# An eight-core audio tower kernel with another instruction order in its front and tail, and three reciprocal roots computed on ScalarE

## The chip, the cores and the metric

The kernel runs on the 8 cores of one Trainium2 chip. Each core computes one of the 8 sequences by itself; nothing is exchanged. The time is the device time of the slowest core, in microseconds (us), and every comparison is between runs on the same chip.

## What is computed

Per sequence, `x` is 750 tokens of 128 features. The output has 748 tokens, since a max over three neighbouring tokens comes in the middle. Everything is in float32.

```python
# 1: convolutional token block
h = silu(conv1(x)); h = silu(conv3(h)); h = conv1(h)
y = layer_norm(h + x) * g + b                          # LayerNorm 1
y = layer_norm(gelu(y @ ff1) @ ff2 + y) * g + b        # LayerNorm 2
h = max over 3 neighbouring tokens of y
# 2: linear attention with decay, 8 heads of 16
n = layernorm(h)                                       # LayerNorm 3
q, k, v = n @ qkv; q = (elu(q)+1)/4; k = elu(k)+1
L = clip(cumsum(log(0.9 + 0.1*sigmoid(n @ decay))))
o = causal sum of (q*exp(L)) (k*exp(-L)) v / the same without v
o = o @ out_w + out_b
h = h + o * rsqrt(mean(o*o) + 1e-8) * scale            # rms norm
# 3: gated mixture of experts, 2 groups of 4
f = layer_norm(h) * g + b                              # last norm
comb, cnt = top 2 of the 4 experts of the better group
return h + swiglu(f @ shared_in) @ shared_out + cnt @ bias
         + sum_e comb[:, e] * (swiglu(f @ expert_in) @ expert_out[e])
```

## The kernel before

A sequence is cut into two chunks of up to 384 tokens (3 tiles of 128), numbered 0 and 1. Each chunk goes through the same list of 41 steps, `STEPS`: `compress conv ln1 y ff1 ln2 z pool ln3 hn v qk ktm cum`, the attention steps `s0` to `t2` (`s` scores, `n` numerators and state, `t` the turn to token-major), `at out res f gate h0..h3 shared cnt`, and `e0..e5` (the experts: two half tiles for each of 3 tiles). Below, `ln3.1` is the step `ln3` of chunk 1. Each engine has a generator `steps(c)` for each chunk that yields after each step, and a string in `ORDERS` says which generator it resumes next: 0, 1, or `w` for a third one that prepares weights. So each engine has a fixed instruction order, and semaphores alone tie the engines together. Chunk 1 trails chunk 0 so that one fills the other's waits.

TensorE (PE) also runs dummy matmuls on a tile `busy` (line 355): `keep_busy(c, name)` puts `FILLS[c][name]` of them ahead of a step. Their result is never read. They wait for nothing, and the one that follows them in PE's queue has to wait for them.

A norm takes four engines. PE puts the centred values into a PSUM bank (L387, L393, L470, L590). ScalarE (ACT) squares each tile and sums it over the features (L692, L767: a square and a read of its accumulator per tile). GpSimd (POOL) raises the 128x3 sums to the power -0.5 (`ALU.pow`: L315 for LayerNorms 1 to 3, L319 for the rms norm, L322 for the last norm). VectorE (DVE) multiplies (L913, L1018, L1034), PE transposes back (L376). The last norm's variance comes from DVE's statistics (L1022, L1025, L1029) instead of squares.

ACT holds one table of functions at a time. `preload_act_table_set` loads one by hand; where a function is not in the table that the compiler takes to be loaded, it adds a load ahead of the instruction. By hand: Silu at the start, Gelu in `conv.1` (L708), `natural_log_exp_and_others` at the end of `ln3` of both chunks (L725), Silu again in `gate` of both (L778). The compiler added one, L777, ahead of the Exp of `gate.1`.

Weights are loaded by DMA: `w_first` from ACT's queue, the rest from SyncE's (SP's), then two small bias tables that wait for POOL to have cleared `brow_s` and `bexp_s` (`padded`), then 1.5 MB `split_staged`. That one is split into two fp32r parts in 8 pieces, `w_hi` by DVE (L901) and `w_lo` by POOL (L306). `h0.0` waits for all of these. In the front, DVE clears `busy`, casts it (L824), which releases PE's first fill, and clears the pads; PE folds two weight products (L360, L362).

In the tail, the products of `e0, e2, e4` are scaled and added by DVE (L1107, alternating between `held` and `acc_odd`), those of `e1, e3` (and `e5` of chunk 0) by ACT (L811) and POOL (L335 to L341). `e5.1`, the last of all, goes to DVE too: four scaled adds and one sum (L1114), then the last output DMA.

## Time and profile before

| | |
|---|---|
| time, median of 3 runs | 105.63 us (105.59 to 105.86) |
| the profiled execution | 105.87 us |
| its span on the slowest core (5), first to last instruction | 103.7 us |
| spans of the 8 cores | 102.4 to 103.7 us |
| granted TensorE clock, mean per core | 0.994 to 1.000 |
| busy PE, DVE, ACT, POOL | 95.3, 63.1, 47.2, 35.2 us |
| fills on PE (L355) | 130, of 667 matmul instructions |

The profiled execution is 2.17 us longer than its span and 0.24 us above the median. PE is busy for 92% of the span, but some of that is fills, so its busy share says little about slack: a fill may stand where PE would have waited. What limits a stretch is read from what PE's next real matmul waits for.

### The profile page before, as it was taken

What the parts mean: (1) busy time and instruction counts of PE and PEld (TensorE: products, weight loads), DVE (VectorE), ACT (ScalarE), POOL (GpSimd) and SP (SyncE); (2) the same over time, 40 slices, a digit from 0 to 9 for tenths busy, and PEclk for the clock granted to TensorE, in tenths of its full rate; (3) what the DMA queues carried; (4) which work ended last, traced back from release to release, by engine and by line L of the source; (5) the groups of instructions that cost most, each with busy time, mean ns of one, the idle gap of its engine ahead of it and who ended that gap; (6) DMA issues with size and microseconds to landing.
All of it is one profiled execution on the core that took longest, in us unless ns stands there. A gap on an engine that the chain in (4) does not pass through costs nothing.

```text
span 103.7 us, 1850 instructions; the slowest of 8 cores (102.4 to 103.7 us)
## 1 busy us (share of the span) xinstructions
PE 95.3 (92%) x667; PEld 77.5 (75%) x667; DVE 63.1 (61%) x208; ACT 47.2 (46%) x138; POOL 35.2 (34%) x54
## 2 busy tenths in 40 slices
PE   1999998999979999999969899999999999999960
PEld 1946757978968864879934489999899998878730
DVE  5731049785226879488769953994774399270471
ACT  4023547704948356474230147474139954417400
POOL 7100020430630019303771211333213095706970
PEclk9999999999999999999999999999999999999999
DMA  2979910000000000000000000000000000000011
GB/s 45 263 180 298 303 57 9 0 0 0 0 0 3 6 0 0 0 0 0 6 0 0 0 0 6 0 0 0 0 3 0 0 6 25 0 25 0 0 50 47
DMA packets 1749, 3.46 MB, mean 33 GB/s; under 512 B 205, under 2 KB 1483, under 8 KB 1613
## 3 DMA queue, kind: packets, MB, share of 16 engines
q1 hardware_dynamic: 1597, 3.25, 12.0%
q10 hardware_dynamic: 144, 0.11, 0.3%
...
q14 instruction: 3, 0.02, 0.1%
...
## 4 chain that ended last, share of the span: by engine, by line
PE 83%; ACT 7%; DVE 7%; issue 1%
PE PS L355 14%; PE PS L530 6%; PE PS L669 5%; PE PS L671 5%; PE PS L670 5%; PE PS L624 3%; PE PS L551 3%; PE PS L625 3%; PE PS L629 3%; PE PS L643 3%; PE PS L496 2%; PE PS L376 2%; PE PS L387 2%; PE PS L570 2%; PE PS L393 2%; PE PS L409 2%
## 5 line engine op out<-in xcount | busy, mean ns | idle before, releaser
L355 PE MATMUL PS<-busy 128*128 128x256 f32 x130 | 24.2, 317 | 2.2 <-DVE busy L824 2.2
L355 PEld LDWEIGHTS PS<-busy 128*128 128x128 f32 x130 | 19.2, 207 | 4.4 <-DVE busy L824 2.2
L315 POOL TENSOR_TENSOR rstd<-var,weights 128x3 f32<-128x3 f32 x6 | 5.3, 891 | 30.0 <-ACT squares L692 30.0
L306 POOL TENSOR_TENSOR w_lo<-split_staged,w_hi 128x384 fp32r<-128x384 f32 x8 | 8.0, 1007 | 7.0 <-DVE w_hi L901 7.0
L811 ACT ACTIVATE scores<-PS,comb 128x128 f32<-128x128 f32 x20 | 5.7, 370 | 8.9 <-PE PS L671 8.9
L913 DVE TENSOR_TENSOR normed<-PS,rstd 128x384 f32<-128x384 f32 x6 | 3.3, 556 | 10.4 <-POOL rstd L315 10.4
L669 PE MATMUL PS<-w_hi,h_hi 128*128 128x512 f32 x24 | 9.5, 396 | 0.0
L671 PE MATMUL PS<-w_hi,h_lo 128*128 128x512 f32 x24 | 9.5, 395 | 0.0
L670 PE MATMUL PS<-w_lo,h_hi 128*128 128x512 f32 x24 | 9.5, 394 | 0.0
L530 PE MATMUL PS<-q_own,k 64*128 64x512 f32 x24 | 8.2, 639 | 1.2 <-DVE scores L980 1.2
L1107 DVE SCALAR_TENSOR_TENSOR held<-PS,comb,held 128x128 f32<-128x128 f32 x14 | 4.9, 347 | 7.3 <-PE PS L671 7.3
L980 DVE TENSOR_TENSOR scores<-PS,weights 128x512 f32<-128x512 f32 x12 | 7.7, 683 | 0.9 <-PE PS L530 0.9
L692 ACT ACTIVATE squares<-PS 128x130 f32<-128x130 f32 x18 | 4.8, 274 | 4.1 <-PE PS L393 2.1
L759 ACT ACTIVATE num<-PS 128x256 f32<-128x256 f32 x6 | 2.3, 378 | 7.5 <-PE PS L551 7.5
L624 PE MATMUL PS<-f_hi,w_hi 128*128 128x384 f32 x16 | 5.6, 349 | 0.0
L335 POOL TENSOR_TENSOR scores<-scores 128x256 f32<-128x256 f32 x5 | 3.7, 738 | 5.0 <-ACT scores L811 5.0
L625 PE MATMUL PS<-f_hi,w_lo 128*128 128x384 f32 x16 | 5.4, 336 | 0.0
L671 PEld LDWEIGHTS PS<-w_hi,h_lo 128*128 128x128 f32 x24 | 4.5, 187 | 1.1
L530 PEld LDWEIGHTS PS<-q_own,k 64*128 64x128 f32 x24 | 2.8, 184 | 3.3 <-issue 2.6
L669 PEld LDWEIGHTS PS<-w_hi,h_hi 128*128 128x128 f32 x24 | 4.5, 188 | 1.0 <-ACT scores L811 0.2
L670 PEld LDWEIGHTS PS<-w_lo,h_hi 128*128 128x128 f32 x24 | 4.5, 188 | 0.8
L1107 DVE SCALAR_TENSOR_TENSOR acc_odd<-PS,comb,acc_odd 128x128 f32<-128x128 f32 x14 | 4.8, 343 | 0.0
...
## 6 DMA issues: line engine op xcount, KB each, us to landing
...
```

The source lines that it names most:

```text
L306: TT(w_lo[:, cols], staged[:, cols], w_hi[:, cols].bitcast(F32), ALU.subtract).then_inc(w_low, 1)
L315: TT(rstd[c][:, :], var[c][:, :], w("halfneg"), ALU.pow).then_inc(s["rstd_ready"], 1)
L355: mm(PS[:, CB * c + FREE_BANK[name], 0:BUSY], busy[:, 0:D], busy[:, :], start=True, stop=True)
L530: mm(PS[:, B + 2 + r, :].rearrange("p (a n) -> p a n", a=GH), k[c][rows, tile(j)], q_own[c][rows, :, tile(j)], start=True, stop=True, tile ...
L624: mm(dst, part(name, 0, lo, hi), f_hi[c][:, :], start=True, stop=False)
L625: mm(dst, part(name, 1, lo, hi), f_hi[c][:, :], start=False, stop=False)
L669: mm(dst, hi, part("expert_out", 0, *cols), start=hh == 0, stop=False)
L670: mm(dst, hi, part("expert_out", 1, *cols), start=False, stop=False)
L671: last = mm(dst, lo, part("expert_out", 0, *cols), start=False, stop=hh == 1)
L811: last = A(prod[c][k % 2][:, e, :], bank(c, 1, e * D, (e + 1) * D), ACT.Identity, scale=comb[c][:, j, 1, e:e + 1])
L980: V.tensor_tensor(sm[c][j % 2][:, b, :, :], src, causal, ALU.mult).then_inc(s["masked"], 1)
L1107: V.scalar_tensor_tensor(dst, src, comb[c][:, j, half, e:e + 1], dst, ALU.mult, ALU.add).then_inc(s["acc"], 1)
```

## The change

1. **Front.** POOL waits for `busy` to be cast before it clears `brow_s`, and takes over the clearing of `h`, `vd`, `second` and `ones2_f` from DVE. PE's fold moves from `conv.0` into its own `w` step, behind the convolution, and `residual` of `conv.0` ahead of it. DVE's weight preparation is cut into more `w` steps, and the small clearings go into them.
2. **Orders.** All four `ORDERS` strings and all `FILLS` are new. There are 152 fills in place of 130: 14 and 14 ahead of everything, 72 and 62 up to `s0.0`, 13 and 23 from there to `gate.0`, 31 and 53 behind it.
3. **Roots.** In `ln3`, `out` and `f` of both chunks, ACT computes exp(-ln(v)/2), two ACTIVATEs of 128x3 (`root`), and POOL's pow at these places is gone. The log/exp table is loaded by hand once, ahead of the squares of `ln3.0`.
4. **Tail.** The last unit `e5.1` is computed in two halves of 256 columns into two PSUM banks. DVE first adds `acc_odd` to `held` and then adds the four experts to `held` one behind the other.

The diff, cut to these:

```diff
-    PE="00011000100110100010100100010110001010001111101010011001101000111101101110101111",
-    ACT="00011000110010100001000110010101000101011101100100101101011000110111111010110111",
+    PE="00w101010010100100010100100010110001010101110110010011001110000111101101111010111",
+    ACT="00101001100010100010001100010110010011001110110001010011110001011111001111010111",
...
-    dict(compress=14, conv=3, ln1=3, ff1=3, ln2=3, z=18, hn=4, v=1, ktm=7, out=5, gate=1, cnt=3, e0=2, e1=5, e2=1, e3=1),
-    dict(conv=2, ln1=3, ff1=4, ln2=12, z=3, pool=6, cum=1, s0=6, out=5, f=6, gate=6, h0=1, e4=1),
+    dict(compress=14, y=4, ff1=1, ln2=3, z=2, pool=1, ln3=1, hn=10, v=4, ktm=4, cum=5, s0=3, f=17, gate=5, cnt=20, e1=4),
+    dict(conv=2, y=18, ff1=1, ln2=1, z=2, cum=1, out=4, f=8, gate=7, h0=2, e5=8),
...
+            MS = nc.gpsimd.memset
+            pool.wait_ge(busy_ready, 2)
+            MS(brow_s[:, :], 0.0).then_inc(padded, 1)
+            MS(bexp_s[:, :], 0.0).then_inc(padded, 1)
+            for c in range(2):
+                MS(h[c][:, POOLED[c]:WIDE], 0.0).then_inc(pads, 1)
+            for c in range(2):
+                MS(vd[c][:, :, :, HE:HP], 0.0).then_inc(pads, 1)
...
-                    if name in ("ln1", "ln2", "ln3"):
+                    if name in ("ln1", "ln2"):
                         pool.wait_ge(s["var_ready"], int(name[2]))
                         TT(rstd[c][:, :], var[c][:, :], w("halfneg"), ALU.pow).then_inc(s["rstd_ready"], 1)
-                    if name == "res":
-
-                        pool.wait_ge(s["var_ready"], 4)
-                        TT(rrms[c][:, :], ss[c][:, :], w("halfneg"), ALU.pow).then_inc(s["rstd_ready"], 1)
-                    if name == "f":
-                        pool.wait_ge(s["var_ready"], 5)
-                        TT(f_rstd[c][:, :], f_ve[c][:, :], w("halfneg"), ALU.pow).then_inc(s["rstd_ready"], 1)
...
+                def root(n, dst, src):
+                    act.wait_ge(s["var_ready"], n)
+                    A(lnv[c][:, :], src[c][:, :], ACT.Ln).then_inc(s["log_step"], 1)
+                    act.wait_ge(s["log_step"], n - 2)
+                    A(dst[c][:, :], lnv[c][:, :], ACT.Exp, scale=-0.5).then_inc(s["rstd_ready"], 1)
...
+                if c == 0:
+                    nc.scalar.preload_act_table_set("natural_log_exp_and_others")
                 square(2, NC1)
+                root(3, rstd, var)
                 act.wait_ge(s["pe_htm"], 1)
                 A(held[c][:, :, :], tiled(bank(c, 0, 0, WIDE)), ACT.Identity).then_inc(s["held_ready"], 1)
-                nc.scalar.preload_act_table_set("natural_log_exp_and_others")
...
                 last.then_inc(s["var_ready"], 1)
+                root(4, rrms, ss)
                 yield "out"
                 yield "res"
+                root(5, f_rstd, f_ve)
                 act.wait_ge(s["pe_f"], 1)
...
+                    if last_unit(c, n):
+                        dve.wait_ge(s["acc"], done)
+                        V.tensor_tensor(held[c][:, j, :], held[c][:, j, :], acc[c][:, j, :], ALU.add).then_inc(s["acc"], 1)
+                        done += 1
+                        for e in range(EG):
+                            dve.wait_ge(s["pe_exp"], n + 1 + e // 2)
+                            dve.wait_ge(s["acc"], done)
+                            if e == EG - 1:
+                                dve.wait_ge(s["chunk_done"], TILES - 1)
+                            V.scalar_tensor_tensor(held[c][:, j, :], bank(c, 1 + e // 2, e % 2 * D, (e % 2 + 1) * D),
+                                                   comb[c][:, j, half, e:e + 1], held[c][:, j, :], ALU.mult,
+                                                   ALU.add).then_inc(s["chunk_done"] if e == EG - 1 else s["acc"], 1)
+                            done += 1
```

**Front, PE.** Before: fills (L355 on `busy`), the compress products of chunk 0 (L409, L410), the fold (L360, L362), the convolution (L425, L427), the residual (L387), the expansion of `ln1.0` (L393), then chunk 1.

```order
L355 MATMUL PS<-busy 128x256 x14
L409 MATMUL PS<-x,weights 64x384
L410 MATMUL PS<-x,weights 64x385
L355 MATMUL PS<-busy 128x256 x3
L360 MATMUL PS<-weights 65x128 x2
L362 MATMUL PS<-weights,twice 4x128
L425 MATMUL PS<-conv_in,weights 64x192 x2
L427 MATMUL PS<-conv_in,weights 64x192 x2
L387 MATMUL PS<-weights,x 128x130 x3
L355 MATMUL PS<-busy 128x256 x3
L393 MATMUL PS<-weights,conv_out 128x130 x3
```

And now (L360 is the fill, L417 and L418 compress, L395 the residual, L430 and L432 the convolution, L367 and L369 the fold, L401 the expansion):

```order
L360 MATMUL PS<-busy 128x256 x14
L417 MATMUL PS<-x,weights 64x384
L418 MATMUL PS<-x,weights 64x385
L395 MATMUL PS<-weights,x 128x130 x3
L430 MATMUL PS<-conv_in,weights 64x192 x2
L432 MATMUL PS<-conv_in,weights 64x192 x2
L367 MATMUL PS<-weights 65x128 x2
L369 MATMUL PS<-weights,twice 4x128
L417 MATMUL PS<-x,weights 64x366
L418 MATMUL PS<-x,weights 64x366
L401 MATMUL PS<-weights,conv_out 128x130 x3
```

Chunk 1's compress products stand ahead of `ln1.0`, and nothing but the residual stands between chunk 0's compress products and its convolution.

**From `out.0` to `f.0`, PE.** Before: bias (L399) and projection (L590) of `out.0`, scores of chunk 1 (L530), its state and numerators (L545, L551), and the transpose of the normed chunk 0 (L376, `f.0`).

```order
L399 MATMUL PS<-brow_r,ones 128x390
L590 MATMUL PS<-weights,at_cm 128x128 x3
L355 MATMUL PS<-busy 128x256 x6
L530 MATMUL PS<-q_own,k 128x512 x4
L545 MATMUL PS<-vd,k_tm 128x136
L551 MATMUL PS<-scores,vd 32x128 x8
L530 MATMUL PS<-q_own,k 128x512 x2
L545 MATMUL PS<-vd,k_tm 128x136
L551 MATMUL PS<-scores,vd 32x128 x8
L376 MATMUL PS<-weights,f_normed 128x128 x3
```

And now (L407 bias, L593 projection, L533 scores, L548 and L554 state and numerators, L565 and L573 turn, L384 the transpose of `f.0`); the first scores product stands ahead of the first row shown:

```order
L407 MATMUL PS<-brow_r,ones 128x390
L593 MATMUL PS<-weights,at_cm 128x128 x3
L533 MATMUL PS<-q_own,k 128x512 x2
L548 MATMUL PS<-vd,k_tm 128x136
L554 MATMUL PS<-scores,vd 32x128 x8
L533 MATMUL PS<-q_own,k 128x512 x2
L548 MATMUL PS<-vd,k_tm 128x136
L554 MATMUL PS<-scores,vd 32x128 x8
L565 MATMUL PS<-state,q 128x136
L573 MATMUL PS<-weights,num 128x68 x2
L360 MATMUL PS<-busy 128x256 x17
L384 MATMUL PS<-weights,f_normed 128x128 x3
```

All three scores of chunk 1 and the turn `t0.1` stand ahead of `f.0`, and its fills went from none to 17.

**From `at.1` to `gate.1`, ACT.** Before: the attention output of chunk 1 (L763), squares (L767), counts and shared sums of chunk 0 (L799, L802), the products of `e1.0` (L811), `f.1` (L773), the Exp of `gate.1` (L777).

```order
L763 ACTIVATE at_cm<-PS 128x384
L767 ACTIVATE squares,ss<-PS 128x130 x3
L799 ACTIVATE counts_cm<-PS 128x384
L802 ACTIVATE acc_odd<-PS 128x384
L811 ACTIVATE scores<-PS,comb 128x128 x4
L773 ACTIVATE f<-PS,weights 128x384
L777 ACT_TABLE_LOAD
L777 ACTIVATE rt_1<-rt_1 128x24
L778 ACT_TABLE_LOAD
```

And now (L778 the attention output, L782 squares, L698 and L700 the root's Ln and Exp, L816 counts, L819 shared sums, L790 `f.1`):

```order
L778 ACTIVATE at_cm<-PS 128x384
L782 ACTIVATE squares,ss<-PS 128x130 x3
L698 ACT_TABLE_LOAD
L698 ACTIVATE ln_var<-ss 128x3
L700 ACT_TABLE_LOAD
L700 ACTIVATE rrms<-ln_var 128x3
L816 ACTIVATE counts_cm<-PS 128x384
L819 ACTIVATE acc_odd<-PS 128x384
L698 ACT_TABLE_LOAD
L698 ACTIVATE ln_var<-f_ve 128x3
L700 ACT_TABLE_LOAD
L700 ACTIVATE f_rstd<-ln_var 128x3
```

Four table loads stand there, one ahead of each Ln and each Exp of the two roots of chunk 1; L777's is gone.

## Rows read from the trace of the kernel before

**Rows 1.** The page: busy time by engine; granted clock by slice.

```profile
PE 95.3 (92%) x667; PEld 77.5 (75%) x667; DVE 63.1 (61%) x208; ACT 47.2 (46%) x138; POOL 35.2 (34%) x54
...
PEclk9999999999999999999999999999999999999999
```

**Rows 2.** Timeline, 0 to 30 us: start, length, engine, line, idle before.

```profile
0.74 1.11 POOL L294 MEMSET brow_s<- 128x1218 f32 x1 [0.29 <-POOLq L1201]
...
1.17 0.97 DVE L824 CAST busy<-scores 128x256 fp32r<-128x256 f32 x1
...
2.19 3.36 PE L355 MATMUL PS<-busy 128*128 128x256 f32 x14 [2.19 <-DVE busy L824]
...
10.79 0.88 PE L393 MATMUL PS<-weights,conv_out 65*128 65x130 f32 x6
...
16.16 0.30 DVE L875 CAST picked<-pick 128x256 fp32r<-128x256 f32 x1
...
16.68 0.85 ACT L715 ACTIVATE ff_hidden<-PS,weights 64x192 f32<-64x192 f32 x2
...
19.30 2.39 PE L355 MATMUL PS<-busy 128*128 128x256 f32 x18
```

**Rows 3.** Timeline, 23 to 30 us: LayerNorm 3 of chunk 0 to v.0.

```profile
23.95 0.56 DVE L940 TENSOR_TENSOR h<-max,z 128x382 f32<-128x382 f32 x1
...
25.63 0.28 ACT L692 ACTIVATE squares<-PS 128x130 f32<-128x130 f32 x1 [0.68 <-PE PS L470]
...
26.72 0.85 POOL L315 TENSOR_TENSOR rstd<-var,weights 128x3 f32<-128x3 f32 x1 [5.18 <-ACT squares L692]
...
27.04 1.28 ACT L725 ACT_TABLE_LOAD   x1
...
27.60 0.56 DVE L913 TENSOR_TENSOR normed<-PS,rstd 128x384 f32<-128x384 f32 x1 [2.82 <-POOL rstd L315]
...
28.33 0.28 ACT L692 ACTIVATE squares<-PS 128x130 f32<-128x130 f32 x1
...
29.11 0.50 ACT L728 ACTIVATE n<-PS 128x384 f32<-128x384 f32 x1
...
29.66 0.96 PE L487 MATMUL PS<-weights,n 128*128 128x136 f32 x6 [0.53 <-ACT n L728]
```

**Rows 4.** Timeline, 30 to 33 us: small Exp and Ln on ACT.

```profile
30.66 0.19 ACT L732 ACTIVATE lam<-PS 128x24 f32<-128x24 f32 x1 [1.05 <-PE PS L487]
...
32.02 0.30 ACT L742 ACTIVATE logl<-lam,weights 128x24 f32<-128x24 f32 x1
```

**Rows 5.** Timeline, 49 to 63 us: from at.0 to h0.0.

```profile
49.74 0.53 PE L582 MATMUL PS<-weights,at 128*128 128x128 f32 x3
...
54.42 1.63 PE L530 MATMUL PS<-q_own,k 64*128 64x512 f32 x4 [0.87 <-DVE scores L980]
...
56.49 0.17 DVE L1029 TENSOR_SCALAR f_ve<-f_mv 128x3 f32<-128x3 f32 x1
...
62.62 0.45 PE L624 MATMUL PS<-f_hi,w_hi 128*128 128x384 f32 x1
```

**Rows 6.** Timeline, 71 to 80 us: the two norms of chunk 1, to h0.1.

```profile
71.44 0.21 ACT L767 ACTIVATION_READ_ACCUMULATOR squares<-PS 128x1 f32 x1
...
74.40 0.17 DVE L1029 TENSOR_SCALAR f_ve<-f_mv 128x3 f32<-128x3 f32 x1
...
77.78 0.67 ACT L773 ACTIVATE f<-PS,weights 128x384 f32<-128x384 f32 x1
...
79.40 0.34 PE L624 MATMUL PS<-f_hi,w_hi 128*128 128x384 f32 x1
```

**Rows 7.** Timeline, 98 us to the end.

```profile
98.74 0.35 DVE L1107 SCALAR_TENSOR_TENSOR held<-PS,comb,held 128x128 f32<-128x128 f32 x1 [1.79 <-PE PS L671]
...
99.71 0.40 PE L671 MATMUL PS<-w_hi,h_lo 128*128 128x512 f32 x1
...
101.30 0.29 DVE L1114 TENSOR_TENSOR held<-held,acc_odd 128x128 f32<-128x128 f32 x1
```

More of the change, by code:

```diff
@@ L355, in keep_busy, with weights @@
                     mm(PS[:, CB * c + FREE_BANK[name], 0:BUSY], busy[:, 0:D], busy[:, :], start=True, stop=True)
-            def fold():
+            def weights():
+                pe.wait_ge(w_next, 16)
+                pe.wait_ge(made, MADE)
                 for n, name in enumerate(("expand_in", "ff2_in")):
@@ L363, in fold @@
                 last.then_inc(folded_pe, 1)
+                yield "fold"
             pe.wait_ge(busy_ready, 2)
@@ L413, in steps @@
                 keep_busy(c, "conv")
-                if c == 0:
-                    pe.wait_ge(w_next, 16)
-                    pe.wait_ge(made, MADE)
-                    fold()
+                pe.wait_ge(w_next, 16)
+                pe.wait_ge(made, MADE)
                 pe.wait_ge(pads, PADS)
-                if c:
-                    residual(xs[c], c, 2)
+                residual(xs[c], c, 2)
                 pe.wait_ge(s["h1_ready"], 2 - c)
@@ L664, in steps @@
                         pe.wait_ge(s["prod_ready"], act_products(c, n - 2))
[L665 to L672 removed]
+                    pieces = [(half, half * BANK, (half + 1) * BANK)]
+                    if last_unit(c, n):
+                        pieces = [(1, BANK, BANK + BANK // 2), (2, BANK + BANK // 2, 2 * BANK)]
+                    for b, lo_col, hi_col in pieces:
+                        dst = PS[:, B + b, 0:hi_col - lo_col]
+                        for hh in range(2):
+                            cols = hh * EXP * D + lo_col, hh * EXP * D + hi_col
+                            hi, lo = h_hi[c][hh][:, tile(j)], h_lo[c][hh][:, tile(j)]
+                            mm(dst, hi, part("expert_out", 0, *cols), start=hh == 0, stop=False)
+                            mm(dst, hi, part("expert_out", 1, *cols), start=False, stop=False)
+                            last = mm(dst, lo, part("expert_out", 0, *cols), start=False, stop=hh == 1)
+                        last.then_inc(s["pe_exp"], 1)
                     yield f"e{n}"
[L675 removed]
+            walk("PE", steps, weights)
         @block.scalar
@@ L840, in _ @@
                 MS(g[c][HALF:HALF + 1, :], 1.0).then_inc(pads, 1)
-                MS(h[c][:, POOLED[c]:WIDE], 0.0).then_inc(pads, 1)
-                MS(vd[c][:, :, :, HE:HP], 0.0).then_inc(pads, 1)
-            MS(h2[1][0:HALF, FRONT[1]:WIDE], 0.0).then_inc(pads, 1)
-            V.memset(second[:, :], -1.0).then_inc(b_split, 1)
-            V.memset(ones2_f[:, :], 1.0)
-            dve.wait_ge(b_split, 1)
-            dve.wait_ge(padded, 6)
-            V.memset(second[0:EXP + 1, 0:1], 0.0)
-            V.memset(second[0:1, 1:2], 0.0)
-            for n in range(2):
-                one = n * (EXP + 1) + EXP
-                for c in range(2):
-                    last = V.memset(cnt9[c][:, :, one:one + 1], 1.0)
-            last.then_inc(b_split, 1)
             dve.wait_ge(w_first, 16)
@@ L860, in _ @@
             V.tensor_scalar(w("center", 0, D), w("ident"), 1.0 / D, None, ALU.subtract).then_inc(made, 1)
-            dve.wait_ge(folded_pe, 1)
-            lo = WCOLS["expand"][0]
-            V.tensor_copy(W[0:HALF + 1, lo:lo + 2 * NC1].rearrange("p (a n) -> p a n", a=2)[:, :, 0:D],
-                          PS[0:HALF + 1, BANKS - 1, 0:2 * D].rearrange("p (a n) -> p a n", a=2)).then_inc(folded, 1)
             def elu_biases():
                 dve.wait_ge(padded, 6)
+                dve.wait_ge(b_split, 1)
+                MS(second[0:EXP + 1, 0:1], 0.0)
+                MS(second[0:1, 1:2], 0.0)
+                for n in range(2):
+                    one = n * (EXP + 1) + EXP
+                    for c in range(2):
+                        last = MS(cnt9[c][:, :, one:one + 1], 1.0)
+                last.then_inc(b_split, 1)
                 V.tensor_scalar_add(elu_s[0:4, :], PS[0:4, BANKS - 1, 2 * D:3 * D], 1.0).then_inc(padded, 1)
@@ L895, in weights @@
             def weights():
+                dve.wait_ge(folded_pe, 1)
+                lo = WCOLS["expand"][0]
+                V.tensor_copy(W[0:HALF + 1, lo:lo + 2 * NC1].rearrange("p (a n) -> p a n", a=2)[:, :, 0:D],
+                              PS[0:HALF + 1, BANKS - 1, 0:2 * D].rearrange("p (a n) -> p a n", a=2)).then_inc(folded, 1)
+                yield "folded"
                 elu_biases()
+                yield "elu rows"
                 split_biases()
+                yield "bias rows"
                 dve.wait_ge(w_staged, 16)
```

48 lines of the change are left out of this document (18 added, 30 removed).

## The prediction

> **What bounds the kernel now.** I read the spans and clocks of the cores first: all 8 lie within 1.3 us, and the granted clock is at the upper of its two levels, 2.4 GHz, in every slice [rows 1]. So no stretch pays for a fallen clock, and 22 more fills can't gain by lifting it. Then the busy times: PE has 92% of the span, ACT 46%, POOL 34% [rows 1]. PE's share counts 130 fills, so the order of time decides, engine by engine: which real matmul waits, and for whom. The timelines show three kinds of stretch. In the front, up to v.0 at 29.66 us, PE and its fills wait on the chain of the norms: squares on ACT, pow on POOL, product on DVE [rows 2, 3]. From 30 to 62 us PE and DVE hand over scores and masks, and PE is hardly idle. From 80 us on PE runs back to back, to its last matmul [rows 7]. The change touches the first, a piece of the second (at.0 to h0.0), the seam between second and third (the norms of chunk 1), and the last 3 us.
>
> **The front.** *Start.* PE's first fill waits for the cast of `busy`, 0.97 us beside POOL's clearing of `brow_s` (0.74 to 1.85 us); a cast of the same 128x256 took 0.30 us later, with POOL idle [rows 2]. POOL now comes behind the cast. Between 0 (the first cast is slow by itself) and 0.67 us, I take 0.65, since the two spans coincide. The 14 fills take 3.36 us [rows 2], 0.24 us each; later ones take about 0.12 (18 from 19.30 us, 2.39 us [rows 2]), and I leave the early rate as it is. POOL's clearing now runs beside DVE's small ones; DVE has to finish before the residual of conv.0. If the two exclude each other, up to 1 us of the gain goes.
>
> *To ln1.0.* Out of the way: 3 early fills and the fold; in the way: chunk 1's compress products (0.75 us). Net 0.1 us later, so ln1.0 (10.79 us [rows 2]) comes 0.75 us earlier.
>
> *To ln3.0.* Chunk 1's compress, squares and table load of Gelu now lie in gaps ahead of the Gelu of chunk 0, which started at 16.68 us right behind that load [rows 2]; it can start at 15.5. ln1.1's squares go before those of ln2.0, and I follow ACT, POOL and DVE with the durations of before: product of ln2.0 done at 19.85 us, z at 21.2, pooled `h` at 22.35 instead of 24.51 (23.95 + 0.56 [rows 3]). Gain 2.15 us.
>
> *ln3.0.* The log/exp load (1.28 us [rows 3]) now stands between the Gelu of chunk 1 and the squares, where before it stood behind them. Gelu ends at 22.2, so the load ends at 23.5; PE would have let the squares start at 23.35, against 25.63 [rows 3]. Gain 2.1. Then the root: POOL's pow took 0.85 us, and from the last squares at 26.64 to the product at 27.60 it was 0.96 [rows 3]. On ACT it is two ACTIVATEs of 128x3. Rows have 0.19 us for a 128x24 Exp with constants and 0.30 for a Ln with a bias column [rows 4]; the root's two have constants only, and with hand-overs they lie between 0.45 and 0.7. I take 0.5. Gain 0.45, and 2.6 us by the product. Behind it, n3 stood behind load and squares of ln2.1 at 29.11 [rows 3]; now behind held and squares, at 26.35. So v.0 starts at 26.9 instead of 29.66: **-2.75 us**, between -1.5 (contention in the clearings, a hand-over missed) and -3.5.
>
> *v.0 to at.0.* It took 20.1 us (29.66 to 49.74 [rows 3, 5]). Two fills less, one table load less, which lay beside PE's and DVE's work; the root of ln3.1 is done earlier but its product stands behind two masks on DVE. **-0.15**, between -0.5 and +0.3.
>
> **at.0 to h0.0.** Before, the masks of s1.1 stood behind the 1.9 us of DVE work of res.0, until f_ve at 56.49, and s1.1 and s2.1 waited for their masks (0.87 us at 54.42 [rows 5]). Now s0.1 is issued ahead of out.0 and res.0 behind the masks of s1.1. Counted from the same at.0 at 49.9: masks of s0.1 done 52.65, of s1.1 54.9, f_ve 57.7, its root on ACT behind num of n1.1 at 58.2, the product 59.1. PE reaches f.0 at 59.4 with its 17 fills (2.0 us), so the fills cover the root. Masks of s2.1 at 60.35, then n2.1, and h0.0 at 61.85 instead of 62.62 [rows 5]. **-0.85**, between -1.4 (no wait at all) and 0 (the fills and the root add up).
>
> **The norms of chunk 1.** Here Silu's table is in place, so each Ln and each Exp of the roots brings its own load, as the piece of ACT's order shows. Rows give 1.28 us for a load, and the next ACTIVATE starts 0.01 us behind one (27.04 + 1.28, then 28.33 [rows 3]). Behind the last squares (71.65, as 71.44 + 0.21 [rows 6]) before: pow, rrms at 72.58. Now: load, Ln, load, Exp = 1.28 + 0.2 + 1.28 + 0.2 + hand-overs = 3.05 against 0.93: +2.1 us. The waiting ones: counts_cm and acc_odd of chunk 0, so PE waits at cnt.0 for 0.7 us in spite of its 20 fills, and DVE's res.1. From rrms to the end of `f` before 5.85 us (78.45 [rows 6]); now held and the statistics end at rrms + 2.0, but counts_cm, acc_odd and the first load keep ACT until +2.7, Ln, load and Exp until +4.4, then product, transpose, `f`: +6.45. So +0.6. One fill less ahead of out.1, a longer gate.1: 0 together. L777's load (1.28) goes, but it lay beside gate.1 on PE. **+2.7 us** at h0.1 (79.40 [rows 6]), between +1.9 (the first load runs in the wait for f_ve) and +3.4.
>
> The Trainium skill, page "ScalarE: Activation LUTs", section "What ACT_TABLE_LOAD costs", puts a drain of about 1.38 us on top of each load of 1.28, and 2.66 us together. The row agrees with the load and shows no drain (0.01 us). By the page, the four loads would cost an estimated 5 us more. Its section "Table sets: the hidden batching unit" has Ln and Exp in one set, for one load; here the set isn't asked for at these places, and the order has two.
>
> **The tail.** From h0.1 to e4.1 PE is back to back; 3 fills go (e2.0, e3.0, e4.1 of one chunk or the other): **-0.35**. Then e5.1. DVE starts on e4.1 at 98.74, and all was done at 101.59, 2.85 us later [rows 7]. Now: four adds until +1.12, the sum with acc_odd +0.33, four adds each behind the other at 0.35 + 0.04; the first waits for PE, whose 8 fills (0.95) and first half (0.7) end at +1.6. 1.6 + 4 x 0.39 = 3.15. Half the unit lies beside PE, but two accumulators became one. **+0.3**, between 0 and +0.6 (POOL's sum of e3.1, queued behind that of e5.0, ends at about +2.7, and the last add waits for it).
>
> **Sum.** -2.75 - 0.15 - 0.85 + 2.7 - 0.35 + 0.3 = -1.1 us. Span 102.6, profiled execution 102.6 + 2.17 = 104.8, and 0.24 under it, as before, a median of **104.5 us**.
>
> **The rivals.** *The front gains little (slower).* POOL's and DVE's clearings exclude each other, so that the weights for PE's residual come 1 us late; then the start is worth nothing, the order of squares slips by one place, and v.0 gains 1.2 instead of 2.75. For it: the cast of 0.97 beside POOL. Against it: DVE's small clearings took 0.06 us beside POOL's too. Time 104.5 + 1.55 = 106.1 us. It decides at a front gain under 1.6 us. Chance 0.17.
>
> *The loads are dearer in place.* Each is followed by as much idle time again: four more times 1.28, less 0.4 under fills, 109 us. No row has such a gap. Chance 0.02. (The page's drain would be this mechanism.)
>
> *The gains only just pay for the loads.* Front -2.0, at.0 to h0.0 -0.4, the rest as above: 105.6 us. For it: each waypoint is worked out with no lost hand-over. Chance 0.13.
>
> *Less is lost behind chunk 1's norms.* The load of the second Ln runs in the wait for f_ve and the fills take up the rest, +1.9, with -3.2 in the front: 103.2 us. Against it: ACT's order puts counts_cm and acc_odd ahead of it. Chance 0.13.
>
> *The change doesn't do what it says:* the roots stay on the critical path only in chunk 1, so without loads they would gain 0.45 each; this is in the sums. That neither front nor roots matter, because PE's fills (22 x 0.12 = 2.6 us) are all in the way, gives 105.6 - 0.65 + 2.6 = 107.6 us. Against it: behind most of them a wait is worked out above. Chance 0.05.
>
> **How the numbers follow.** The forecast has 0.50. About 0.3% is what a measurement of this kernel can tell from no change. Faster by more: 0.48 of the forecast, the 0.13 with less lost, 0.04 of the case at 105.6, 0.65 together. Within: 0.02 of the forecast, 0.06 of that case, 0.02 of the first rival, 0.10. Slower: 0.15 of the first rival, 0.03 of that case, 0.02 and 0.05, 0.25. The bounds of the terms taken together put the forecast's own range at 103.3 to 105.4; to hold 8 in 10 the whole one reaches to 102.9 and, into the first rival, to 106.4.
>
> **What would show it.** PE's first fill at 1.5 us; v.0's first product at 26.9; h0.0 at 58.9 (2.9 + 0.85 earlier); four loads of 1.28 us on ACT between squares and f of chunk 1; PE idle ahead of cnt.0 by about 0.7 us and of f.1 by 0.4; h0.1 at 78.4; the last DVE add ending 3.15 us behind DVE's start on e4.1. It would be wrong if the front moved less than 1.6 us or if PE waits long behind the loads.

## The result and the profile after

| | before | after |
|---|---|---|
| time, median | 105.61 us (105.35 to 105.86) | 106.59 us (106.50 to 106.71) |
| the profiled execution, its span | 105.87, 103.7 us | 106.71, 104.5 us |
| spans of the 8 cores | 102.4 to 103.7 us | 103.3 to 104.5 us |
| end of the last DVE add | 101.59 us | 102.45 us |

The changed kernel is slower by 0.98 us: ratio 1.0087, 95% interval 1.0063 to 1.0111. The forecast was 104.5 us, 1.1 us faster. The time lies outside the range as well, by 0.2 us. Times, here and below, are medians of all executions of a kernel; one execution each of one_table_few_fills, few_fills, pow_all, f0_10_fills and combined_fewer_fills was slower (108.64, 113.79, 113.71, 115.93 and 105.76 us), as was one of before (116.82); the ratios leave these out, and they move the medians by 0.1 us at most.

The page of after, busy time by engine and granted clock by slice, answers to [rows 1]:

```profile
PE 98.6 (94%) x695; PEld 80.9 (77%) x695; DVE 63.1 (60%) x202; ACT 52.3 (50%) x152; POOL 30.9 (30%) x54
...
PEclk9999999999999999999999999999999999999999
```

PE is busier by 3.3 us and ACT by 5.1 us (twelve ACTIVATEs of 0.2 for the roots, and two table loads more in all: four new ones, while L777's and the one in `ln3` of chunk 1 are gone); the clock is at its upper level (2.4 GHz) throughout, as before. Neither says where the time went. The waypoints of the prediction do. Each row of the table is the time from the waypoint above it; the last column is what was forecast for the difference.

| stretch | before | after | difference | forecast |
|---|---|---|---|---|
| start to v.0 | 29.66 | 26.78 | -2.88 | -2.75 |
| v.0 to at.0 | 20.08 | 20.66 | +0.58 | -0.15 |
| at.0 to h0.0 | 12.88 | 12.53 | -0.35 | -0.85 |
| h0.0 to h0.1 | 16.78 | 19.93 | +3.15 | +2.7 |
| h0.1 to DVE's start on e4.1 | 19.34 | 19.19 | -0.15 | -0.35 |
| from there to the last add | 2.85 | 3.36 | +0.51 | +0.3 |
| sum | 101.59 | 102.45 | +0.86 | -1.1 |

Timeline of after, 0 to 31 us (start, length, engine, line, idle before), which answers to [rows 2] and [rows 3]:

```profile
1.17 0.29 DVE L841 CAST busy<-scores 128x256 fp32r<-128x256 f32 x1
...
1.52 3.36 PE L360 MATMUL PS<-busy 128*128 128x256 f32 x14 [1.52 <-DVE busy L841]
...
24.56 0.21 ACT L698 ACTIVATE ln_var<-var 128x3 f32<-128x3 f32 x1
24.80 0.20 ACT L700 ACTIVATE rstd<-ln_var 128x3 f32<-128x3 f32 x1
...
25.03 0.56 DVE L928 TENSOR_TENSOR normed<-PS,rstd 128x384 f32<-128x384 f32 x1 [1.75 <-ACT rstd L700]
...
26.78 0.96 PE L490 MATMUL PS<-weights,n 128*128 128x136 f32 x6
...
27.05 2.93 POOL L318 TENSOR_TENSOR w_lo<-split_staged,w_hi 128x384 fp32r<-128x384 f32 x3
...
28.07 0.98 DVE L962 TENSOR_SCALAR lam_den<-lam 128x24 f32<-128x24 f32 x1 [0.39 <-ACT lam L747]
...
30.85 0.55 PE L389 MATMUL PS<-weights,k 128*128 128x128 f32 x3 [0.42 <-DVE k L968]
```

The cast takes 0.29 us with POOL waiting behind it, where it took 0.97 [rows 2], and the fills start 0.67 us earlier. The root is two ACTIVATEs of 0.2 us. The last three rows are new: POOL has three pieces of `w_lo` in one go, and a small DVE operation beside them, `lam_den`, takes 0.98 us (0.18 before). PE then waits 0.42 us for `k`.

Timeline of after, 55 to 60 us, which answers to [rows 5]:

```profile
55.26 2.28 PE L360 MATMUL PS<-busy 128*128 128x256 f32 x17
...
57.38 0.49 PE L384 MATMUL PS<-weights,f_normed 128*128 128x128 f32 x3
...
55.69 0.86 DVE L1049 TENSOR_SCALAR f_normed<-held,f_mv,f_rstd 128x128 f32<-128x128 f32 x3 [0.51 <-ACT f_rstd L700]
...
59.97 0.45 PE L627 MATMUL PS<-f_hi,w_hi 128*128 128x384 f32 x1
```

`f_normed` is done at 56.55 us. PE comes to it at 57.38, behind its 17 fills, so some 0.8 us of them cover nothing.

The norms of chunk 1 answer to [rows 6]. This is the chain of waits of after (start, length, what), from the squares to the transpose, without its steps of 0.04 us and less:

```profile
68.16 0.89 ACT squares L782 x6
69.07 1.28 ACT L698
70.36 0.20 ACT ln_var L698
70.58 1.28 ACT L700
71.88 0.20 ACT rrms L700
72.08 0.39 ACT counts_cm L816
72.52 0.56 PE PS L653 x3
73.10 0.49 ACT acc_odd L819
73.61 1.28 ACT L698
74.91 0.20 ACT ln_var L698
75.13 1.28 ACT L700
76.42 0.21 ACT f_rstd L700
76.70 0.23 issue
76.92 0.61 DVE f_normed L1049 x2
77.58 0.55 PE PS L384 x3
```

All four loads (the entries of 1.28 us) are on the chain that sets the end, 5.12 us of it, and PE is on it for only 0.56 us between 68.14 and 77.58. Yet PE shows next to no waiting. Its own rows there:

```profile
72.52 0.55 PE L653 MATMUL PS<-bexp_r,counts_cm 128*128 128x128 f32 x3 [0.34 <-ACT counts_cm L816]
...
77.58 0.55 PE L384 MATMUL PS<-weights,f_normed 128*128 128x128 f32 x3 [0.26 <-DVE f_normed L1049]
...
79.90 0.33 PE L627 MATMUL PS<-f_hi,w_hi 128*128 128x384 f32 x1
```

Two waits, 0.60 us in all, because 20 fills ahead of `cnt.0` and 8 ahead of `f.1` stand in the rest. Whoever reads PE's waits alone doesn't find the loads.

The tail, which answers to [rows 7]:

```profile
99.09 0.35 DVE L1121 SCALAR_TENSOR_TENSOR held<-PS,comb,held 128x128 f32<-128x128 f32 x1 [3.06 <-PE PS L678]
...
100.75 1.70 DVE L1133 SCALAR_TENSOR_TENSOR held<-PS,comb,held 128x128 f32<-128x128 f32 x4 [0.21 <-PE PS L678]
```

### The profile page after: what moved, and what is told of

It reads as the page before. It is cut to its first block, busy times and chain, and to the rows that moved or that the text cites. A ratio compares the mean times of both kernels' runs of the same rounds, so it can differ in the third digit from the quotient of the medians.

```text
span 104.4 us, 1917 instructions; the slowest of 8 cores (103.3 to 104.5 us)
## 1 busy us (share of the span) xinstructions
PE 98.6 (94%) x695; PEld 80.9 (77%) x695; DVE 63.1 (60%) x202; ACT 52.3 (50%) x152; POOL 30.9 (30%) x54
## 4 chain that ended last, share of the span: by engine, by line
PE 80%; ACT 10%; DVE 6%; issue 1%; POOL 1%; DVEq 0%; POOLq 0%
PE PS L360 13%; PE PS L533 7%; PE PS L676 4%; PE PS L678 4%; PE PS L677 4%; PE PS L554 3%; PE PS L395 3%; PE PS L627 3%; PE PS L401 3%; PE PS L628 3%; PE PS L632 3%; PE PS L384 3%; ACT L700 2%; ACT L698 2%; PE PS L573 2%; PE PS L417 2%
## 5 line engine op out<-in xcount | busy, mean ns | idle before, releaser
L360 PE MATMUL PS<-busy 128*128 128x256 f32 x152 | 26.0, 308 | 1.5 <-DVE busy L841 1.5
L360 PEld LDWEIGHTS PS<-busy 128*128 128x128 f32 x152 | 21.6, 203 | 2.3 <-DVE busy L841 1.5
L676 PE MATMUL PS<-w_hi,h_hi 128*128 128x512 f32 (+1 forms) x26 | 9.9, 380 | 0.0
L678 PE MATMUL PS<-w_hi,h_lo 128*128 128x512 f32 (+1 forms) x26 | 9.8, 377 | 0.0
L677 PE MATMUL PS<-w_lo,h_hi 128*128 128x512 f32 (+1 forms) x26 | 9.8, 377 | 0.0
L327 POOL TENSOR_TENSOR rstd<-var,weights 128x3 f32<-128x3 f32 x4 | 3.5, 875 | 18.0 <-ACT squares L705 18.0
L1121 DVE SCALAR_TENSOR_TENSOR held<-PS,comb,held 128x128 f32<-128x128 f32 x12 | 4.2, 347 | 7.0 <-PE PS L678 7.0
L330 POOL TENSOR_TENSOR f_lo<-f,f_hi 128x384 fp32r<-128x384 f32 x2 | 2.0, 1004 | 19.6 <-DVE f_hi L1064 19.6
L533 PE MATMUL PS<-q_own,k 64*128 64x512 f32 x24 | 7.6, 641 | 0.0
L1121 DVE SCALAR_TENSOR_TENSOR acc_odd<-PS,comb,acc_odd 128x128 f32<-128x128 f32 x12 | 4.1, 343 | 0.0
## 6 DMA issues: line engine op xcount, KB each, us to landing
weights<-wpack ACTq DMA_DIRECT2D x1, 104.0 KB, 3.7
```

Of the source, the lines that this page charges most:

```text
L360: mm(PS[:, CB * c + FREE_BANK[name], 0:BUSY], busy[:, 0:D], busy[:, :], start=True, stop=True)
L533: mm(PS[:, B + 2 + r, :].rearrange("p (a n) -> p a n", a=GH), k[c][rows, tile(j)], q_own[c][rows, :, tile(j)], start=True, stop=True, tile ...
L676: mm(dst, hi, part("expert_out", 0, *cols), start=hh == 0, stop=False)
L677: mm(dst, hi, part("expert_out", 1, *cols), start=False, stop=False)
L678: last = mm(dst, lo, part("expert_out", 0, *cols), start=False, stop=hh == 1)
L1121: V.scalar_tensor_tensor(dst, bank(c, half, e * D, (e + 1) * D), comb[c][:, j, half, e:e + 1], dst, ALU.mult, ALU.add).then_inc(s["acc"], 1)
```

## The experiments

**Theory.** The four loads of the roots of chunk 1 stand on the chain between the squares and `f`, and the fills that were put beside them hold PE once they are gone. Three smaller losses add to it: POOL's pieces beside `lam_den`, too many fills ahead of `f.0`, and the serial tail. **Rival A:** the roots themselves are at fault, and pow on POOL is the better place for them. **Rival B:** the 22 additional fills are what costs, wherever the loads are.

The kernel before ran again beside each group of experiments, at 105.61 to 105.69 us, and not all groups ran on the same chip, so a difference between kernels of different groups is uncertain by some 0.1 us (an estimate from before's medians). The ratios are to it.

| kernel | time, us | ratio to before, 95% interval |
|---|---|---|
| before | 105.61 to 105.69 | |
| after | 106.59 | 1.0087 [1.0063, 1.0111] |
| one_table | 105.52 | 0.9987 [0.9973, 1.0000] |
| one_table_few_fills | 103.73 | 0.9820 [0.9799, 0.9841] |
| few_fills | 108.86 | 1.0276 [1.0215, 1.0337] |
| pow_chunk1 | 104.09 | 0.9857 [0.9841, 0.9873] |
| pow_all | 104.33 | 0.9867 [0.9849, 0.9885] |
| pool_pieces_early | 106.28 | 1.0067 [1.0045, 1.0090] |
| f0_10_fills | 105.84 | 1.0019 [1.0003, 1.0034] |
| old_tail | 106.27 | 1.0066 [1.0043, 1.0089] |
| late_clearing_undone | 107.15 | 1.0139 [1.0125, 1.0154] |
| late_clearing_in_before | 104.89 | 0.9926 [0.9912, 0.9940] |
| combined | 102.53 | 0.9702 [0.9688, 0.9717] |
| combined_fewer_fills | 101.11 | 0.9568 [0.9556, 0.9580] |

### The loads, with the fills as they are: one_table

```diff
                 A(atc[c][:, :], bank(c, 2, 0, WIDE), ACT.Identity).then_inc(s["atc_ready"], 1)
+                if c:
+                    nc.scalar.preload_act_table_set("natural_log_exp_and_others")
                 yield "at"
```

One load by hand behind the attention output of chunk 1, ahead of its squares; the four of the compiler are gone. Chunk 0 needs none: no other table comes between its `ln3` and its roots.

> The changed kernel with one table load in place of four: the log/exp table is loaded by hand behind the attention output of chunk 1 (L778), so that both roots of chunk 1 find it. Its fills stay. Theory (the four loads on ACT and the fills put there for them cost the changed kernel its gain): rrms of chunk 1 comes 2.3 us earlier (two loads of 1.28 out of the chain, the new one 0.26 in the way of the squares), but PE still has its 20, 4, 8 and 7 fills, so only its waits ahead of cnt.0 (0.34) and f.1 (0.26) go: 0.6 us, about 106.0 against 106.6. Rival (the loads are hidden and something else is late there): no change, 106.6.

Measured 105.52 us, 1.07 us less than after, more than the 0.6 that was expected. PE waits neither at `cnt.0` nor at `f.1` now: it comes to `cnt.0` 0.50 us earlier, counted from the start of the fills ahead of it, and from there to `f.1` takes 4.54 us instead of 5.06, more than the idle times of 0.34 and 0.26 us in its rows. The rest isn't gained, since the fills remain.

### The loads and their fills: one_table_few_fills

```diff
-    dict(compress=14, y=4, ff1=1, ln2=3, z=2, pool=1, ln3=1, hn=10, v=4, ktm=4, cum=5, s0=3, f=17, gate=5, cnt=20, e1=4),
-    dict(conv=2, y=18, ff1=1, ln2=1, z=2, cum=1, out=4, f=8, gate=7, h0=2, e5=8),
+    dict(compress=14, y=4, ff1=1, ln2=3, z=2, pool=1, ln3=1, hn=10, v=4, ktm=4, cum=5, s0=3, f=17, gate=5, cnt=3, e0=2, e1=5),
+    dict(conv=2, y=18, ff1=1, ln2=1, z=2, cum=1, out=4, f=6, gate=6, h0=1, e5=8),
```

The line of one_table stays, and the fills from `cnt.0` to `h0.1` are as before the change: 23 in place of 41.

> As one_table, and from cnt.0 to h0.1 the fill counts of the kernel before (3, 2, 5, 6, 6, 1 in place of 20, 0, 4, 8, 7, 2). Theory: h0.1 comes 2.7 us earlier than in the changed kernel, time about 103.9. Rival (the fills weren't in the way, since DVE or POOL is late there too): within 0.5 us of one_table.

Measured 103.73 us, as expected: 2.86 us less than after. ACT, DVE and PE from 66 to 78 us:

```profile
66.93 1.28 ACT L780 ACT_TABLE_LOAD   x1
...
68.90 0.21 ACT L784 ACTIVATION_READ_ACCUMULATOR squares<-PS 128x1 f32 x1
69.14 0.20 ACT L698 ACTIVATE ln_var<-ss 128x3 f32<-128x3 f32 x1
69.38 0.20 ACT L700 ACTIVATE rrms<-ln_var 128x3 f32<-128x3 f32 x1
...
72.21 0.86 DVE L1051 TENSOR_SCALAR f_normed<-held,f_mv,f_rstd 128x128 f32<-128x128 f32 x3 [0.51 <-ACT f_rstd L700]
...
76.93 0.34 PE L627 MATMUL PS<-f_hi,w_hi 128*128 128x384 f32 x1
```

The one load ends at 68.21 and the squares start at 68.22, 1.26 us behind PE's projection (66.96); in after they start 0.97 us behind it. So it holds them up by 0.29 us (0.26 was expected), and PE shows no wait behind it. The last square is read at 69.11, and `rrms` is done 0.47 us behind that, in place of 3.03, and h0.1 starts at 76.93 instead of 79.90. The product of the last norm starts 4.45 us earlier than in after (76.66).

### The fills, with the loads as they are: few_fills

The same two lines of `FILLS`, without the hand load. By rival B this gains; the theory expected it to give about nothing.

> The changed kernel with its four table loads, and the fill counts of the kernel before from cnt.0 to h0.1 (3, 2, 5, 6, 6, 1 in place of 20, 0, 4, 8, 7, 2). It tells whether the added fills cost time by themselves. Theory (the fills stand where PE waits for the loads anyway): PE waits at cnt.0 and f.1 instead, h0.1 moves by less than 0.3 us, time 106.3 to 106.6. Rival (the 17 more fills there are the loss, 17 x 0.12 = 2 us): 104.6.

Measured 108.86 us, 2.27 us more than after. Both expectations missed. PE and its clock on two cores tell why. The profile is of the execution of 113.79 us, in which core 1 took 111.6 us and was already some 6 us late at its table load of `gate.0` (66.19, against 60.18 in after); cores 0 and 2, shown here, took 106.6 and 103.9 us. Core 0, timeline of PE from 66 us, and stretches of 2 us (busy time of PE, PEld, DVE, ACT, POOL with their counts, then the granted clock, DMA share and GB/s):

```profile
72.19 0.90 PE L653 MATMUL PS<-bexp_r,counts_cm 128*128 128x128 f32 x3 [2.37 <-ACT counts_cm L816]
...
73.42 0.63 PE L676 MATMUL PS<-w_hi,h_hi 128*128 128x512 f32 x1
...
78.72 0.40 PE L677 MATMUL PS<-w_lo,h_hi 128*128 128x512 f32 x1
```

```profile
70.00:72.00 2.00, 0.00 (x0) 0.00 (x0) 0.15 (x1) 1.96 (x5) 0.00 (x0) 0.96 0.00 0
72.00:74.00 2.00, 1.81 (x7) 1.72 (x8) 1.70 (x10) 0.99 (x3) 0.00 (x0) 0.50 0.00 0
...
78.00:80.00 2.00, 2.00 (x12) 1.74 (x11) 0.57 (x3) 0.00 (x0) 0.00 (x0) 0.83 0.02 4
```

Core 2 of the same execution:

```profile
72.08 0.55 PE L653 MATMUL PS<-bexp_r,counts_cm 128*128 128x128 f32 x3 [2.37 <-ACT counts_cm L816]
...
70.00:72.00 2.00, 0.00 (x0) 0.00 (x0) 0.26 (x1) 1.97 (x4) 0.00 (x0) 1.00 0.00 0
72.00:74.00 2.00, 1.92 (x11) 1.71 (x12) 1.60 (x10) 1.34 (x3) 0.00 (x0) 1.00 0.00 0
```

Without fills PE is idle for 2.37 us ahead of `cnt.0` on both cores. On core 0 the clock falls to its lower level (1.2 GHz) at the end of this idle time and stays there until about 78.7 us, and the matmul of 512 columns takes 0.63 us instead of 0.40. Core 2 keeps 2.4 GHz. In each of the four executions four or five of the eight cores had a mean clock of 0.965 to 0.985 and spans of 104.2 to 106.7 us (core 1 of the profiled one apart), and the others a clock of 1.000 and 103.4 to 104.0 us, about the span of after's cores (103.3 to 104.5 us). So the fills beside the loads cost next to nothing while the loads are there; with the loads and without the fills the clock falls on some of the cores, and the slowest of these sets the time. Together with the two runs before, that makes a square:

| | fills of after | fewer fills |
|---|---|---|
| four loads | 106.59 us | 108.86 us |
| one load | 105.52 us | 103.73 us |

Neither the loads alone nor the fills alone account for the 2.86 us. Rival B falls: the 18 fills cost 1.79 us where the loads are gone, and next to nothing beside them.

### Pow in the place of the roots: pow_chunk1 and pow_all

```diff
-                    if name in ("ln1", "ln2"):
+                    if name in ("ln1", "ln2", "ln3"):
                         pool.wait_ge(s["var_ready"], int(name[2]))
                         TT(rstd[c][:, :], var[c][:, :], w("halfneg"), ALU.pow).then_inc(s["rstd_ready"], 1)
+                    if name == "res":
+                        pool.wait_ge(s["var_ready"], 4)
+                        TT(rrms[c][:, :], ss[c][:, :], w("halfneg"), ALU.pow).then_inc(s["rstd_ready"], 1)
+                    if name == "f":
+                        pool.wait_ge(s["var_ready"], 5)
+                        TT(f_rstd[c][:, :], f_ve[c][:, :], w("halfneg"), ALU.pow).then_inc(s["rstd_ready"], 1)
...
-                root(3, rstd, var)
...
-                root(4, rrms, ss)
...
-                root(5, f_rstd, f_ve)
```

That is pow_all, on top of the fewer fills and without a hand load in `at`; pow_chunk1 has it for the rms norm and last norm of chunk 1 only.

> The changed kernel with the roots of the rms norm and the last norm of chunk 1 as pow on GpSimd again, and the fill counts of the kernel before from cnt.0 to h0.1. Theory: the stretch from h0.0 to h0.1 takes 16.8 us as in the kernel before, in place of 19.9, so about 103.4 us; pow costs 0.45 us more per root than ScalarE's pair with its table in place, but needs no load, so it and one_table_few_fills come within 0.6 us of each other. Rival (the rest of the change costs what is lost): above 105.6.

> The changed kernel with all its roots as pow on GpSimd again (LayerNorm 3, rms norm and last norm of both chunks), and the fill counts of the kernel before from cnt.0 to h0.1; front, orders and tail stay as changed. It isolates what ScalarE's roots bring where their table is in place. Theory: LayerNorm 3 of chunk 0 comes 0.45 us later than in pow_chunk1, the last norm of chunk 0 is hidden under its 17 fills, so 103.4 + 0.45, about 103.9. Rival (the small front gain of the root is caught by fills and by POOL's other work): within 0.2 us of pow_chunk1.

Measured 104.09 and 104.33 us, against 103.73 with the roots on ACT and one load; 103.4 and 103.9 were expected. Timeline of pow_chunk1, 72 to 81 us:

```profile
72.94 0.86 DVE L1057 TENSOR_SCALAR f_normed<-held,f_mv,f_rstd 128x128 f32<-128x128 f32 x3 [0.96 <-POOL f_rstd L333]
...
76.91 1.28 ACT L802 ACT_TABLE_LOAD   x1
...
80.87 0.44 PE L633 MATMUL PS<-f_hi,w_hi 128*128 128x384 f32 x1 [0.41 <-DVE q_exp L1090]
```

DVE waits 0.96 us for pow where it waited 0.51 for the root. Even so the stretch from h0.0 to h0.1 takes 16.82 us, as expected, 0.36 less than in one_table_few_fills (17.18). More than that is lost behind it: from h0.1 to DVE's start on e4.1 pow_chunk1 takes 20.13 us against 19.16. The Exp of `gate.1` brings a load of its own again, the one at 76.91, with ACT's load of Silu behind it, and PE waits 0.41 us for DVE's `q_exp`. Rival A falls: pow isn't the better place as long as the table's load serves the Exp of the gate too, and the 2.5 us between after and pow_chunk1 come back with the roots on ACT as well. That it is this load that costs the 0.97 us fits the rows, but no run took it away alone. Of `ln3` on ACT the traces have 0.42 us at v.0 (26.79 in pow_chunk1, 27.21 in pow_all), of which 0.21 is left at at.0 (47.45 and 47.66); in the times it can't be told, as the intervals of the two overlap.

### POOL's pieces ahead of LayerNorm 3: pool_pieces_early

```diff
-    POOL="0010010110100w001001000011w11111ww1001011w10100w010110w0w0010100100011110001001111110111",
+    POOL="0010010110100wwww001001000011111111001011w10100w010110w0w0010100100011110001001111110111",
```

> The changed kernel with only POOL's order changed: the pieces 2 to 4 of the split weights (w_lo) stand ahead of the pow of ln2.1, where POOL is idle, and not behind it, where they run from 27.05 to 29.98 us beside DVE's lam_den of chunk 0 (0.98 us there, 0.18 in the kernel before). Theory (that collision is what made v.0 to at.0 0.6 us longer than before): lam_den takes 0.2 us and its wait ahead of ktm.0 (0.42 us) goes, 0.4 to 0.7 us less, 105.9 to 106.2. Rival (the 14 fills of that stretch are in the way): below 0.2 us, 106.5.

Measured 106.28 us, 0.31 less, where 0.4 to 0.7 was expected. DVE and POOL, 22 to 28 us:

```profile
22.22 1.70 DVE L916 CAST w_hi<-split_staged 128x384 fp32r<-128x384 f32 x3
...
22.66 3.10 POOL L318 TENSOR_TENSOR w_lo<-split_staged,w_hi 128x384 fp32r<-128x384 f32 x3 [2.46 <-DVE w_hi L916]
...
27.90 0.18 DVE L962 TENSOR_SCALAR lam_den<-lam 128x24 f32<-128x24 f32 x1 [0.39 <-ACT lam L747]
```

`lam_den` takes 0.18 us. The three casts of `w_hi`, now beside POOL's pieces, take 1.70 us instead of 0.89, but nothing on the chain waits for them. From v.0 to at.0 there are 20.46 us instead of 20.66. The rest of the loss of that stretch, 0.38 us, lies ahead of `s0.0`: from there to at.0 all three kernels, before included, take 14.24 us. In after three fills stand directly ahead of `s0.0` (32.67, 0.60 us), where before there were none, and PE goes from them straight into its product at 33.20, though DVE and ACT had `q_own` done at 31.45. That points at them, but no run took them away alone, so that they are the rest isn't shown.

### Fewer fills ahead of f.0: f0_10_fills

```diff
-    dict(compress=14, y=4, ff1=1, ln2=3, z=2, pool=1, ln3=1, hn=10, v=4, ktm=4, cum=5, s0=3, f=17, gate=5, cnt=20, e1=4),
+    dict(compress=14, y=4, ff1=1, ln2=3, z=2, pool=1, ln3=1, hn=10, v=4, ktm=4, cum=5, s0=3, f=10, gate=5, cnt=20, e1=4),
```

> The changed kernel with 10 fills ahead of f.0 in place of 17. In its trace DVE has the normed tile done at 56.5 us and PE comes to f.0 at 57.4, behind its fills. Theory (7 of these fills are longer than the wait that they stand in): 0.85 us less, 105.7. Rival (the scores' masks, which DVE finishes at 57.7, hold h0.0): less than 0.3 us, 106.3 to 106.6.

Measured 105.84 us, 0.75 less, as expected. PE, 56 to 60 us:

```profile
56.46 0.55 PE L384 MATMUL PS<-weights,f_normed 128*128 128x128 f32 x3
...
59.11 0.45 PE L627 MATMUL PS<-f_hi,w_hi 128*128 128x384 f32 x1
```

Both start some 0.9 us earlier, and the trace still shows no wait of PE for `f_normed`: the seven fills were on the critical path.

### The old tail: old_tail

```diff
-                    pieces = [(half, half * BANK, (half + 1) * BANK)]
-                    if last_unit(c, n):
-                        pieces = [(1, BANK, BANK + BANK // 2), (2, BANK + BANK // 2, 2 * BANK)]
+                    dst = PS[:, B + half, :]
...
-                        V.tensor_tensor(held[c][:, j, :], held[c][:, j, :], acc[c][:, j, :], ALU.add).then_inc(s["acc"], 1)
...
+                        dve.wait_ge(s["chunk_done"], TILES - 1)
+                        V.tensor_tensor(held[c][:, j, :], held[c][:, j, :], acc[c][:, j, :],
+                                        ALU.add).then_inc(s["chunk_done"], 1)
```

`e5.1` as before the change, without its 8 fills.

> The changed kernel with the last unit e5.1 as in the kernel before: one product of 512 columns, two accumulators, one sum at the end, and no fills ahead of it. Theory (half the unit in advance gains less than the chain of four adds and the 8 fills cost; from DVE's start on e4.1 to the last add the changed kernel took 3.36 us, the one before 2.85): 0.5 us less, 106.1. Rival (the tail is bound by the last chunk sums on POOL and the output DMAs): no change.

Measured 106.27 us, 0.32 less, where 0.5 was expected. DVE's last unit and sum:

```profile
98.86 0.35 DVE L1118 SCALAR_TENSOR_TENSOR held<-PS,comb,held 128x128 f32<-128x128 f32 x1 [3.06 <-PE PS L674]
...
101.55 0.29 DVE L1125 TENSOR_TENSOR held<-held,acc_odd 128x128 f32<-128x128 f32 x1
```

From DVE's start on e4.1 to the end 2.98 us, against 3.36. Alternating between two accumulators, an add starts every 0.26 us; four on one take 1.70.

### The start: late_clearing_undone and late_clearing_in_before

```diff
             MS = nc.gpsimd.memset
-            pool.wait_ge(busy_ready, 2)
             MS(brow_s[:, :], 0.0).then_inc(padded, 1)
```

The first takes this line out of after; the second puts it into before, alone.

> The changed kernel without POOL's wait for the cast of busy, so that the clearing of brow_s runs beside that cast again. Theory (the cast of 128x256 takes 0.97 us beside a clearing and 0.29 alone, and PE's first fill waits for it): everything 0.65 us later, 107.2 us. Rival (the front has slack behind its 14 and 18 fills): less than 0.2 us, 106.6 to 106.8.

> The kernel before with one line more: POOL waits for the cast of busy before it clears brow_s. The other direction of late_clearing_undone. Theory: PE's first fill at 1.5 us in place of 2.2, and the whole span 0.65 us shorter, 105.0 us. Rival (in the order of before, DVE's small clearings, which end at 5.9 us, hold PE's fold, so the start gives nothing): 105.4 to 105.7.

Measured 107.15 us, 0.56 more than after, and 104.89 us, 0.79 less than the 105.68 of before. So this wait, one line, is worth 0.6 to 0.8 us in either kernel, and the gain of 0.67 us at the start passes to the end nearly or quite in full.

### All together: combined and combined_fewer_fills

`combined` is one_table_few_fills with the edits of pool_pieces_early, f0_10_fills and old_tail. `combined_fewer_fills` takes out 13 more fills:

```diff
-    dict(compress=14, y=4, ff1=1, ln2=3, z=2, pool=1, ln3=1, hn=10, v=4, ktm=4, cum=5, s0=3, f=10, gate=5, cnt=3, e0=2, e1=5),
-    dict(conv=2, y=18, ff1=1, ln2=1, z=2, cum=1, out=4, f=6, gate=6, h0=1),
+    dict(compress=14, y=4, ff1=1, ln2=3, z=2, pool=1, ln3=1, hn=10, v=4, ktm=4, cum=5, s0=3, f=10, gate=5, cnt=3),
+    dict(conv=2, y=18, ff1=1, ln2=1, z=2, cum=1, out=4, gate=6, h0=1),
```

> one_table_few_fills with the edits of pool_pieces_early, f0_10_fills and old_tail added. Each of these was measured alone on the changed kernel at 0.3, 0.75 and 0.3 us less. Theory (they lie one behind the other on PE's chain, so they add): 103.73 - 1.35, about 102.4 us. Rival (ahead of cnt.0 the chain over ScalarE takes over, or the shorter fills let the clock fall): 103.0 or more, with the granted clock below 1 on some cores in the second case.

> As combined, without the 3 fills ahead of s0.0, the 7 ahead of e0.0 and e1.0 and the 6 ahead of f.1 (16 fills less): in the trace of one_table_few_fills DVE has the normed tile of f.1 done at 73.07 us and PE comes to it at 74.78, behind 11 fills. Theory (fills that are longer than the wait they stand in cost their length): 1.3 us less at f.1 and 0.3 at s0.0, about 100.8 to 101.0 us. Rival (PE is less busy and its clock falls, as in few_fills): a granted clock under 0.99 on some cores and more than 102.4 us.

The text of the second speaks of the three fills ahead of `s0.0` too; the kernel that ran kept them (`s0=3`). Measured 102.53 and 101.11 us. By the single runs, combined should be 106.59 - 2.86 - 0.31 - 0.75 - 0.32 = 102.35, so the four causes add up within 0.2 us. The second is the best version found, 4.3% faster than before. In its profiled execution the cores show mean clocks of 0.994 to 1.000, as those of before do. The 13 fills covered next to nothing and weren't needed for the clock.

## Why the prediction was wrong, by its steps

**The front: right.** PE's first fill, the cast, the log/exp load hidden behind the Gelu and the root at 0.5 us came as worked out, -2.88 for -2.75. POOL's and DVE's clearings don't exclude each other; the first rival, which had the front gain 1.2 us, falls.

**v.0 to at.0: wrong in sign.** The prediction took -0.15, with +0.3 as its worst, and looked at fills, loads and the root of ln3.1. It didn't follow POOL's pieces of `w_lo`, which the new order puts beside `lam_den`, on the chain from v.0 to the scores. It had the price in its hands: the cast of 0.97 us beside POOL [rows 2] was the reason for its first term. `lam_den` takes 0.98 us for 0.18. Of the 0.73 us missed, 0.2 to 0.3 is this (pool_pieces_early); the rest lies ahead of `s0.0` and isn't isolated.

**at.0 to h0.0: the size.** The norm came as forecast: `f_normed` done 9.1 us behind at.0, forecast 9.2. The step "the fills cover the root" was wrong at its other end. PE came to `f.0` 0.44 us later than worked out, 0.8 us behind what it was to wait for: the 17 fills held it for 2.12 us (55.26 to 57.38), not 2.0, and it reached them 0.32 us later. -0.35 for -0.85; with ten fills 0.75 us come back. The prediction's own waypoints (at.0 at 49.9, h0.0 at 61.85) make this term -0.93, not -0.85.

**The norms of chunk 1: the mechanism right, the size short.** Four loads, each followed by its ACTIVATE 0.01 to 0.02 us behind its end, put 3.03 us between squares and rrms, forecast 3.05. Behind it the prediction counted 6.45 us to the end of `f`; it was 6.76, because acc_odd waits 0.64 us for PE's `cnt.0`, which itself had waited for counts_cm: the loads push a hand-over in front of the next loads. One fill more ahead of `h0.1` adds 0.1. Together +3.15 for +2.7, within its bounds of +1.9 and +3.4. "For these places the set isn't asked for" was the right reading, and one_table shows its worth.

The Trainium skill, page "ScalarE: Activation LUTs", section "What ACT_TABLE_LOAD costs", adds a drain of about 1.38 us to each load. The trace disagrees: the squares end 0.02 us ahead of the first of the four loads, and the ACTIVATE behind each starts within 0.02 us of its end. Its section "Table sets: the hidden batching unit" has Ln and Exp in one set; the trace of one_table_few_fills agrees: with that set loaded once by hand, the load at 66.93 serves both roots and the gate's Exp.

**The tail: the size.** +0.51 for +0.3. The serial adds took 1.70 us from 100.75, forecast as 1.56 from 1.6 us behind DVE's start; they began 1.66 behind it. To e4.1, -0.15 for -0.35: three fills less were worth half of what was taken.

**The sum.** The misses are 0.73, 0.50, 0.45, 0.20 and 0.21 us, all one way, less 0.13 in the front: 1.96 us. No rival had this course. "The gains only just pay" came nearest and named what happened, hand-overs lost at several waypoints, but stopped at 105.6 us (its own terms add up to 105.7). Four of the six terms came out within the bounds given for them, one had none, and v.0 to at.0 is outside. But all were worked out along a chain on which no hand-over is lost and nothing collides, so their errors go to one side and don't cancel in the sum. The largest single cost is the 2.86 us for the loads and the fills laid beside them: without it the change is faster than before, at 103.73 us. The prediction had most of that cost, +2.7 us, in its sum. What turned its sign is the rest: the hand-overs and fills of the other stretches, of which the runs give back 0.31, 0.75 and 0.32 us, each too little alone and by these single runs enough together.
